# First feed-forward of a two-layer model: two routed experts for each token instead of all eight

## The chip, the cores and the metric

The kernel runs on one core of a Trainium2 chip. Its time is the device time of one execution in microseconds (us). TensorE (PE) multiplies, VectorE (DVE) and ScalarE (ACT) work elementwise, GpSimd (POOL) works elementwise and issues the indirect DMAs, SyncE (SP) issues the plain DMAs. In the rows, PEld is PE's weight load, PEclk the clock that TensorE was granted as a share of 2.4 GHz (0.50 is 1.2 GHz).

## What is computed

2048 tokens of width 256 pass through an embedding with a correction, attention, the first feed-forward, a second attention and a second feed-forward. The change touches the first feed-forward alone:

```python
def _L0_ffn_ref(x, gate_w, gate_b, sw1, sb1, sw2, sb2, w1, b1, w2, b2):
    t = x.reshape(-1, Dm)                                   # 2048 x 256, normalized
    shared = _gelu(t @ sw1 + sb1) @ sw2 + sb2               # 256 -> 256 -> 256
    probs = jax.nn.softmax(t @ gate_w + gate_b, axis=-1)    # 8 experts
    topk_p, topk_i = jax.lax.top_k(probs, K)                # K = 2
    combine = jnp.zeros((T, E), t.dtype).at[jnp.arange(T)[:, None], topk_i].set(topk_p)
    h = _gelu(jnp.einsum('td,edf->etf', t, w1) + b1[:, None, :])
    y = jnp.einsum('etf,efd->etd', h, w2) + b2[:, None, :]
    routed = jnp.einsum('te,etd->td', combine, y)
    return (routed + shared).reshape(Bb, Ss, Dm)
```

`combine` holds two nonzero weights for each token, so six of its eight experts contribute zero.

## The kernel before, in words

Tokens lie in 16 slots of 128 rows; `h` (128 x 16 x 256) stays on the chip through all stages. The stages run one after the other, each ended by a barrier. An operand of full precision is cut in a high and a low part (ACT writes `hi`, another engine `lo` = value - `hi`), and `accumulate` with `three` (lines 60 to 69) multiplies it in three passes.

`build_ffn0` (line 702) first normalizes: `Norm` (line 302) has DVE write `xn` for a slot (line 337), PE turn it (line 361), ACT copy `x_hi` (line 351) and DVE write `x_lo` (line 342). Then it runs nine experts over all 2048 tokens: number 0 is the shared one, with weight 1 in column 0 of `combine`, 1 to 8 are the routed ones. For an expert and each of four chunks `cc` of 512 tokens, `hidden` (line 795) makes 2 x 6 matmuls of 512 columns, ACT applies Gelu twice (lines 870 and 873), DVE writes `hid_lo` (line 951), `output` (line 806) makes 24 matmuls of 256 columns, and DVE adds `p_y` times the token's weight into `h` (line 993). The two weight buffers are loaded by SP an expert ahead, cut by ACT (line 859) and by DVE (line 944; that of expert 0 by POOL, line 775). The gate's 64 small matmuls (lines 788 and 790) and the choice of the two best (`gate_part`, line 909) lie inside expert 0. `turn_combine` (line 821) and `weigh_b2` (line 828) add the output biases in experts 7 and 8. `Stats.rows` (line 289) takes the row statistics for the next stage.

An expert's loop body is the same whatever the gate chose. Three stages of this kernel already use indirect DMA on POOL: the embedding fetches its rows with it (lines 197 and 199), the second feed-forward fetches rows (line 1670) and adds results to the output rows (line 1679).

## Time and profile before

| | us |
|---|---|
| median of 3 runs | 1542.78 (1542.22 to 1545.0) |
| profiled execution, its own time | 1544.8 |
| span of the profiled execution | 1543.0 |
| first feed-forward, first instruction to last statistics | 409.1 to 653.3 |

PE is busy for 92% of the span, DVE for 61%, ACT for 44% and POOL for 27%. In a row of the timeline stand the start, the duration, engine and line, operation and tiles, the count, and in brackets the idle time before it with what ended it. Matmul durations overlap, so PE's pace is read from start to start.

### The profile page before, as it was taken

To read this page: it belongs to the slowest core of one execution; us is meant where nothing else is said; L and a number is where in the kernel's file an instruction comes from. 1 tells how busy PE (TensorE), PEld (TensorE's weight loads), DVE (VectorE), ACT (ScalarE), POOL (GpSimd) and SP (SyncE) were. 2 spreads that over 40 slices of the span, in tenths; PEclk is the share of its full clock that TensorE was granted. 3 is DMA by queue.
4 is the path that set the end of the run, shared out by engine and by line. 5 is a ranking of instruction groups with operands and counts; after the bars stand their busy time and mean duration, and the time that the engine had idled before them with its cause. 6 is when DMAs were issued, how large, how long until landed. Compare 5 with 4: busy or idle time off the path is not lost. (4 is left out here: it accounts for less than half of the span.)

```text
span 1543.0 us, 26826 instructions
## 1 busy us (share of the span) xinstructions
PE 1425.4 (92%) x9582; PEld 1239.9 (80%) x9582; DVE 936.7 (61%) x1987; ACT 678.7 (44%) x1193; POOL 421.7 (27%) x347
## 2 busy tenths in 40 slices
PE   6899999999699999889999962999999999999996
PEld 5589999998489999667888852888888888888885
DVE  3647878889856655666787874455444454444442
ACT  2334444444354555223444532454445455444542
POOL 6300000000000000040000004466656666556653
PEclk9799999999799999969999985999999999999998
DMA  2200000000101000010000032354444555444532
GB/s 59 89 8 15 8 15 7 0 1 1 43 14 29 27 14 0 2 55 8 2 1 1 2 125 101 84 102 103 103 97 96 111 117 115 105 95 99 102 58 28
DMA packets 41505, 78.77 MB, mean 51 GB/s; under 512 B 7625, under 2 KB 28626, under 8 KB 39250
## 3 DMA queue, kind: packets, MB, share of 16 engines
q0 software_dynamic: 25856, 35.68, 13.3%
q1 hardware_dynamic: 15570, 42.05, 8.6%
q8 instruction: 49, 0.80, 0.2%
q14 instruction: 30, 0.25, 0.1%
HBM read 56.73 MB, written 20.97 MB: 50 GB/s over the span
## 5 line engine op out<-in xcount | busy, mean ns | idle before, releaser
L1679 POOL DMA_INDIRECT out<-f_y,f_slot_i x128 | 212.1, 1657 | 196.7 <-ACT f_y L1781 176.3
L68 PE MATMUL f_p_y<-f_w_hi,f_hid_hi 128*128 128x256 f32 x800 | 232.1, 290 | 1.3 <-DVE all_h L993 1.3
L68 PE MATMUL f_p_y<-f_w_hi,f_hid_lo 128*128 128x256 f32 x800 | 225.3, 282 | 0.0
L68 PE MATMUL f_p_y<-f_w_lo,f_hid_hi 128*128 128x256 f32 x800 | 225.3, 282 | 0.0
L68 PEld LDWEIGHTS f_p_y<-f_w_hi,f_hid_hi 128*128 128x128 f32 x800 | 151.7, 190 | 8.9 <-issue 2.1
L68 PEld LDWEIGHTS f_p_y<-f_w_hi,f_hid_lo 128*128 128x128 f32 x800 | 153.2, 191 | 0.0
L68 PEld LDWEIGHTS f_p_y<-f_w_lo,f_hid_hi 128*128 128x128 f32 x800 | 152.1, 190 | 1.2
L1820 DVE TENSOR_TENSOR f_hid<-f_p_value,f_silu 128x512 f32<-128x512 f32 x128 | 88.3, 690 | 105.5 <-PE f_p_value L68 105.5
L1670 POOL DMA_INDIRECT f_rows<-xn_rows,f_slot_i x128 | 136.6, 1067 | 53.5 <-issue 35.0
L1772 ACT CAST f_hid_hi<-f_hid 128x512 fp32r<-128x512 f32 x128 | 79.4, 621 | 154.3 <-DVE f_hid L1820 154.3
L1825 DVE TENSOR_TENSOR f_hid_lo<-f_hid,f_hid_hi 128x512 fp32r<-128x512 f32 x128 | 89.0, 695 | 69.3 <-ACT f_hid_hi L1772 66.5
L870 ACT ACTIVATE f_hid<-f_p_hid,f_b_now 128x512 f32<-128x512 f32 x72 | 49.6, 689 | 101.2 <-PE f_p_hid L68 99.7
L1781 ACT ACTIVATE f_y<-f_p_y,f_weight 128x256 f32<-128x256 f32 x128 | 53.7, 473 | 88.7 <-issue 48.1
L1424 DVE TENSOR_TENSOR f_w_lo<-f_w,f_w_hi 128x1024 fp32r<-128x1024 f32 x45 | 55.1, 1225 | 61.0 <-ACT f_w_hi L1419 61.0
L951 DVE TENSOR_TENSOR f_hid_lo<-f_hid,f_hid_hi 128x512 fp32r<-128x512 f32 x72 | 49.7, 692 | 69.7 <-ACT f_hid_hi L873 69.7
L1767 ACT ACTIVATE f_silu<-f_p_gate 128x512 f32<-128x512 f32 x128 | 76.0, 594 | 33.8 <-PE f_p_gate L68 32.8
L771 POOL MEMSET f_combine<- 128x16 f32 x1 | 0.1, 126 | 329.4 <-POOLq L116 329.4
L993 DVE SCALAR_TENSOR_TENSOR all_h<-f_p_y,f_combine,all_h 128x256 f32<-128x256 f32 x144 | 62.7, 478 | 19.3 <-PE f_p_y L68 17.6
L1219 PE MATMUL a_p_o<-a_v,a_prob_t 128*128 128x68 f32 x512 | 66.1, 272 | 4.7 <-DVE a_o L1344 4.4
L1219 PEld LDWEIGHTS a_p_o<-a_v,a_prob_t 128*128 128x128 f32 x512 | 62.1, 191 | 9.4 <-issue 9.3
L593 ACT COPY a_prob_t<-a_p_t 128x512 f32<-128x512 f32 x64 | 37.3, 584 | 71.4 <-PE a_p_t L539 71.3
L548 PE MATMUL a_p_o<-a_v,a_prob_t 128*128 128x65 f32 (+1 forms) x512 | 64.8, 270 | 4.0 <-DVE a_o L672 4.0
(295 smaller groups left out, 3792.5 us busy)
## 6 DMA issues: line engine op xcount, KB each, us to landing
f_w<-in_f_w SPq DMA_DIRECT2D x16, 1024.0 KB, 5.3
f_w<-in_f_w SPq DMA_DIRECT2D x16, 512.0 KB, 5.4
f_w_raw<-in_f_w SPq DMA_DIRECT2D x9, 512.0 KB, 3.6
a_w_raw<-in_a_w SPq DMA_DIRECT2D x8, 256.0 KB, 2.6
out<-all_h SPq DMA_DIRECT2D x1, 2048.0 KB, 12.2
xn_rows<-router_ln_xn SPq DMA_DIRECT2D x4, 512.0 KB, 8.0
f_rows<-xn_rows,f_slot_i POOLq DMA_INDIRECT x128, 3.0
out<-f_y,f_slot_i POOLq DMA_INDIRECT x128, 3.9
```

Of the source, the lines that this page charges most:

```text
L68: mm = pe.matmul(out, lhs, rhs, start=first and n == 0, stop=last and n == len(pairs) - 1)
L548: mm = pe.matmul(p_o[:, n * VW0:(n + 1) * VW0], prob_t[jj % 2][:, n, :], vs[:, 4 * (jj // 2) + n, 2 * vp + jj % 2, :], start=True, stop=True)
L993: dve.scalar_tensor_tensor(h[:, s, :], p_y[t // 2][:, (t % 2) * F:(t % 2 + 1) * F], weight, h[:, s, :], ALU.mult, ALU.add).then_inc(y_adde ...
L1219: mm = pe.matmul(p_o[:, n * HG * VW1:(n + 1) * HG * VW1], prob_t[(g - 3) % 2][:, n, :], v[:, 4 * b + n, head - head % HG:head - head % HG ...
L1424: dve.tensor_tensor(lo, raw, hi.bitcast(F32), ALU.subtract).then_inc(self.lo_ok, 1)
L1670: pool.indirect_dma_start(out=rows[cc][:, q, :], out_offset=None, in_=rows_d, in_offset=slots(e, HALF * cc + q)).then_inc(rows_in[cc], 16)
L1679: pool.indirect_dma_start(out=out_rows, out_offset=slots(e, b), in_=y[cc][:, q, :], in_offset=None, compute_op=ALU.add).then_inc(added[b], 16)
L1767: act.activation(silu[f % 2][:], p_gate[f % 2][:], ACT.Silu).then_inc(silu_ok, 1)
L1772: act.copy(hid_hi[:, f, :], hid[f % 2][:]).then_inc(hid_hi_ok, 1)
L1781: act.activation(y[cc][:, q, :], p_y[q % (HALF - 1)][:, 0:F], ACT.Copy, scale=weight[par][:, HALF * cc + q:HALF * cc + q + 1]).then_inc(y_ ...
L1820: dve.tensor_tensor(hid[f % 2][:], p_value[f % 2][:], silu[f % 2][:], ALU.mult)\
L1825: dve.tensor_tensor(hid_lo[:, f, :], hid[f % 2][:], hid_hi[:, f, :].bitcast(F32), ALU.subtract).then_inc(hid_lo_ok, 1)
```

## The change

Only the shared expert still runs over all tokens. While it does, each token's two largest logits are chosen on DVE (`hot`, a 0/1 table for expert, choice and slot), counted on PE with a triangular matrix (`count_places`), and turned into a place: the 4096 (token, choice) pairs are sorted by expert, each expert's part rounded up to 128, which gives 39 tiles whatever the choice. `lanes` and `make_table` invert the places into two lists of row numbers for each tile, `take_i` and `give_i`, and `expert_i` holds each tile's expert. The weights of all nine experts are cut up front and stay on the chip; POOL writes every `w_lo`. The normalized rows are stored to DRAM (`xn_d`).

Then 39 tiles run through a pipeline of four steps on PE (`turn`, `expand`, `turn_hidden`, `reduce`), each engine in its own fixed order. POOL fetches a tile's 128 rows of 1 KB and scatters its 128 results to a new DRAM tensor `y_rows`. PE and DVE load the tile's expert from `expert_i` into a register (`value_load`), and the weight operands of 12 matmuls and the bias row are addressed through it. After the last scatter SP loads `y_rows` back in order of tokens (8 x 512 KB), and DVE adds them into `h` with the two softmax weights. The whole is unrolled. Left out below are the allocations, the constants that POOL writes at the start (12 small instructions, ahead of `gate_lo`), 15 DVE instructions of 128 x 128 for the choice, 16 of at most 128 x 256 for the places, and the unchanged parts.

```diff
+PICKS = 2
+NT = PICKS * T // P + E0 - 1
+Y_ROWS = PICKS * T + NT * P
...
+def build_ffn0(nc, c, h, stats, gate_d, gate_b_d, w_d, b1_d, b1r_d, b2_d, xn_d, y_d):
...
+    J = PICKS * S
+    QUARTER = J // 4
+    TABLE = NT + NT % 2
+    DEEP, AHEAD = 4, 6
...
+        def pipeline(steps):
+            for i in range(NT + len(steps) - 1):
+                for n, step in enumerate(steps):
+                    if 0 <= i - n < NT:
+                        step(i - n)
...
+            def load(e):
                 wait(sync, w_lo_ok, e - 1)
                 sync.dma_start(w_raw[e % 2][:], w_d[e]).then_inc(w_in[e % 2], 16)
...
+            def store(i):
+                sync.wait_ge(norm.xn_ok, 4 * i + 4)
+                sync.dma_start(xn_d[4 * i:4 * i + 4].rearrange("s b f -> b s f"), norm.xn[:, 4 * i:4 * i + 4, :])\
+                    .then_inc(xn_stored, 16)
...
+            sync.dma_start(gate[:], gate_d).then_inc(gate_in, 16)
+            load(0)
+            load(1)
+            for dst, src in ((gate_b[:], gate_b_d[0:1].partition_broadcast(P)), (b1[:], b1_d[:, 0, :]),
+                             (b2[:], b2_d), (b1_rows[:, 1:NE, :], b1r_d.partition_broadcast(P))):
+                sync.dma_start(dst, src).then_inc(small_in, 16)
+            store(0)
+            load(2)
+            store(1)
+            load(3)
+            store(2)
+            store(3)
+            for e in range(4, NE):
+                load(e)
+            for i in range(DEEP):
+                sync.wait_ge(given[i], 16 * len(range(i, NT, DEEP)))
+            for i in range(CH):
+                for k in range(PICKS):
...
+                    sync.dma_start(dst, src).then_inc(back_in[i], 16)
...
             pool.wait_ge(gate_hi_ok, 1)
             pool.tensor_tensor(gate_lo, gate[:], gate_hi.bitcast(F32), ALU.subtract).then_inc(gate_lo_ok, 1)
...
+            for e in range(NE):
+                pool.wait_ge(w_hi_ok, e + 1)
+                pool.tensor_tensor(w_lo[:, :, :, e, :], w_raw[e % 2][:], w_hi[:, :, :, e, :].bitcast(F32), ALU.subtract)\
+                    .then_inc(w_lo_ok, 1)
+            pool.wait_ge(xn_stored, 16 * CH)
+            pool.wait_ge(take_ok, 1)
...
+            def gather(t):
+                wait(pool, turned, t - AHEAD + 1)
+                pool.indirect_dma_start(out=rows[t % AHEAD][:], out_offset=None, in_=rows_d,
...
+                    .then_inc(rows_in[t % AHEAD], 16)
...
+            def scatter(t):
+                pool.wait_ge(y_ok, t + 1)
...
+                pool.indirect_dma_start(out=y_rows, in_=y[t % DEEP][:], in_offset=None,
...
+                    .then_inc(given[t % DEEP], 16)
+            for t in range(AHEAD - 1):
+                gather(t)
+            for t in range(NT):
+                if t + AHEAD - 1 < NT:
+                    gather(t + AHEAD - 1)
+                scatter(t)
...
+            def count_places():
+                pe.wait_ge(hot_ok, PICKS)
...
+            def make_table():
+                pe.wait_ge(norm.lo_ok, S)
+                for j in range(J):
+                    if j % QUARTER == 0:
+                        pe.wait_ge(lane_ok, j // QUARTER + 1)
+                        pe.wait_ge(tile_ok, j // QUARTER + 1)
+                    mm = pe.matmul(p_tab[:, 0:TABLE], lane[:, j, :], tile_v[:, j, :], start=j == 0, stop=j == J - 1)
+                mm.then_inc(table_made, 1)
...
+            def beside(s):
+                if s >= 3:
+                    gate_logits(s - 3)
+            norm.tensor(pe, beside)
+            for s in range(S - 3, S):
+                gate_logits(s)
+            for cc in range(2):
+                for m in range(K):
+                    hidden(cc, m)
+            count_places()
+            for cc in range(4):
+                output(cc)
+                if cc < 2:
+                    for m in range(K):
+                        hidden(cc + 2, m)
+            make_table()
+            turn_combine()
+            weigh_b2()
+            expert = {}
...
+            def turn(t):
+                expert[t] = pe.value_load(expert_i[0:1, t:t + 1], min_val=1, max_val=E0)
+                pe.wait_ge(rows_in[t % AHEAD], used(AHEAD, t))
...
+                wait(pe, xt_lo_ok, t - 1)
+                for k in range(K):
+                    mm = pe.transpose(p_x[t % 2][:, k * P:(k + 1) * P], rows[t % AHEAD][:, k * P:(k + 1) * P],
+                                      c["ident"][:])
+                mm.then_inc(turned, 1)
...
+            def expand(t):
+                pe.wait_ge(xt_lo_ok, t + 1)
...
+                wait(pe, act1_ok, t - 1)
+                accumulate(pe, p_h[t % 2][:, 0:F], [t3 for k in range(K) for t3 in three(
+                    xt_hi[t % 2][:, k, :], xt_lo[t % 2][:, k, :],
+                    w_hi[:, 0, k, bass.ds(expert[t], 1), :].squeeze(1),
+                    w_lo[:, 0, k, bass.ds(expert[t], 1), :].squeeze(1))]).then_inc(made1, 1)
+            def turn_hidden(t):
+                pe.wait_ge(act1_ok, t + 1)
...
+                wait(pe, ht_lo_ok, t - 1)
...
+                mm.then_inc(turned1, 1)
+            def reduce(t):
+                pe.wait_ge(ht_lo_ok, t + 1)
...
+                wait(pe, y_ok, t - 1)
+                accumulate(pe, p_y[t % 2][:, 0:F], [t3 for k in range(K) for t3 in three(
+                    ht_hi[t % 2][:, k, :], ht_lo[t % 2][:, k, :],
...
+                    w_lo[:, 1, k, bass.ds(expert[t], 1), :].squeeze(1))]).then_inc(made2, 1)
...
+            pipeline((turn, expand, turn_hidden, reduce))
...
+            def beside(s):
+                if s == 1:
...
+                if s in (4, 7, 12):
+                    cut((4, 7, 12).index(s))
+            norm.scalar(act, beside)
+            act.wait_ge(small_in, 64)
+            gelu(0)
+            cut(3)
+            gelu(1)
+            cut(4)
+            gelu(2)
+            cut(5)
+            gelu(3)
+            for e in range(6, NE):
+                cut(e)
+            act.wait_ge(top_ok, 2)
...
+            def gelu_rows(t):
+                act.wait_ge(biased, t + 1)
+                act.activation(act1[t % 2][:], act1[t % 2][:], ACT.Gelu).then_inc(act1_ok, 1)
...
+            def copy_y(t):
+                act.wait_ge(made2, t + 1)
+                wait(act, given[t % DEEP], used(DEEP, t) - 16)
+                act.copy(y[t % DEEP][:], p_y[t % 2][:, 0:F]).then_inc(y_ok, 1)
...
+            pipeline((cut_rows, gelu_rows, cut_hidden, copy_y))
...
+            def lanes(i):
...
+                dve.tensor_tensor(lane[:, cols, :], c["iota_p"][:].unsqueeze(1).to_broadcast([P, QUARTER, P]),
...
+            add_y(0)
+            cut_hid(1)
+            cut_hid(2)
+            lanes(0)
...
+            dve.tensor_scalar_add(expert_i[:], of_tile[:], 1.0).then_inc(expert_ok, 1)
+            add_y(1)
+            cut_hid(3)
+            lanes(1)
+            add_y(2)
+            lanes(2)
+            lanes(3)
+            dve.wait_ge(table_made, 1)
+            chain(dve.tensor_copy(second[:], p_tab[:, 0:TABLE]))
+            chain(dve.scalar_tensor_tensor(size[:], second[:], -1.0, second[:], ALU.mult, ALU.max))
+            dve.tensor_scalar(take_i[:], size[:], -1.0, 0.0, ALU.add, ALU.max).then_inc(take_ok, 1)
...
+            add_y(3)
...
+            dve.wait_ge(exped, 2)
...
+            dve.tensor_tensor(routed, routed, pick[:], ALU.add).then_inc(combine_ok, 1)
+            dve.wait_ge(y_added, 8)
+            for i in range(S // 2):
...
+            def cut_rows(t):
+                expert[t] = dve.value_load(expert_i[0:1, t:t + 1], min_val=1, max_val=E0)
+                dve.wait_ge(xt_hi_ok, t + 1)
...
+            def add_b1(t):
+                dve.wait_ge(made1, t + 1)
+                wait(dve, turned1, t - 1)
+                dve.tensor_tensor(act1[t % 2][:], p_h[t % 2][:, 0:F], b1_rows[:, bass.ds(expert[t], 1), :].squeeze(1), ALU.add)\
...
+            for i in range(CH):
+                dve.wait_ge(back_in[i], 16 * PICKS)
...
+                        dve.scalar_tensor_tensor(h[:, s, :], src[:, s, :], weight[k][:, s:s + 1], h[:, s, :],
+                                                 ALU.mult, ALU.add).then_inc(back_added, 1)
+                for s in range(4 * i, 4 * i + 4):
+                    dve.wait_ge(back_added, 8 * i + 5 + s % 4)
                     stats.rows(dve, s)
```

## Rows read from the trace of the kernel before

**Rows 1.** Page: the span and the count of instructions
```profile
span 1543.0 us, 26826 instructions
```

**Rows 2.** Busy time by stretches of the stage: engines, granted clock, DMA share, GB/s
```profile
409.00:425.00 16.00, 10.27 (x33) 5.02 (x33) 12.77 (x34) 9.05 (x22) 2.69 (x3) 0.50 0.33 102
453.00:624.00 171.00, 169.70 (x1082) 153.39 (x1080) 104.46 (x244) 86.46 (x140) 0.00 (x0) 1.00 0.05 16
409.00:653.50 244.50, 233.01 (x1440) 205.42 (x1440) 149.81 (x359) 113.75 (x189) 2.69 (x3) 0.95 0.07 20
```

**Rows 3.** Timeline of DVE: the weight cuts of two experts in a row
```profile
534.62 1.22 DVE L944 TENSOR_TENSOR f_w_lo<-f_w_raw,f_w_hi 128x1024 fp32r<-128x1024 f32 x1
557.11 1.22 DVE L944 TENSOR_TENSOR f_w_lo<-f_w_raw,f_w_hi 128x1024 fp32r<-128x1024 f32 x1
```

**Rows 4.** Timeline of the normalization: POOL's cut and DVE beside it; ACT to DVE
```profile
416.76 2.34 POOL L775 TENSOR_TENSOR f_w_lo<-f_w_raw,f_w_hi 128x1024 fp32r<-128x1024 f32 x1 [3.00 <-ACT f_w_hi L859]
...
417.42 1.83 DVE L337 TENSOR_SCALAR f_ln_xn<-all_h,all_mv,f_ln_rstd 128x256 f32<-128x256 f32 x1
...
419.51 0.40 DVE L337 TENSOR_SCALAR f_ln_xn<-all_h,all_mv,f_ln_rstd 128x256 f32<-128x256 f32 x1
...
420.03 0.37 ACT L351 CAST f_x_hi<-f_p_misc 128x256 fp32r<-128x256 f32 x1 [2.33 <-PE f_p_misc L361]
...
420.49 0.41 DVE L342 TENSOR_TENSOR f_x_lo<-f_p_misc,f_x_hi 128x256 fp32r<-128x256 f32 x1
...
424.36 0.42 DVE L342 TENSOR_TENSOR f_x_lo<-f_p_hid,f_x_hi 128x256 fp32r<-128x256 f32 x1 [0.23 <-ACT f_x_hi L351]
```

**Rows 5.** Timeline of PE: two of the gate's matmuls
```profile
432.59 0.26 PE L788 MATMUL f_p_misc<-f_gate_cut,f_x_hi 128*128 128x16 f32 x1
432.70 0.25 PE L790 MATMUL f_p_misc<-f_gate_cut,f_x_lo 128*128 128x8 f32 x1
```

**Rows 6.** Timeline of DVE: two 128 x 128 steps of the choice
```profile
448.66 0.29 DVE L916 TENSOR_TENSOR f_logit<-f_p_misc,f_logit 128x128 f32<-128x128 f32 x1
448.98 0.29 DVE L917 TENSOR_REDUCE f_row<-f_logit 128x16 f32<-128x128 f32 x1
```

**Rows 7.** Groups by line in the stage: busy us, mean ns
```profile
L951 DVE TENSOR_TENSOR f_hid_lo<-f_hid,f_hid_hi 128x512 fp32r<-128x512 f32 x72 | 49.7, 692 | 69.7 <-ACT f_hid_hi L873 69.7
L859 ACT CAST f_w_hi<-f_w_raw 128x1024 fp32r<-128x1024 f32 x9 | 9.4, 1048 | 0.0
L291 DVE BATCH_NORM_STATS2 all_stats<-all_h 128x6 f32<-128x256 f32 x16 | 6.3, 398 | 0.0
```

**Rows 8.** Timeline: a quarter of the bias matmuls on PE; four weighted adds on DVE
```profile
622.30 1.99 PE L834 MATMUL f_p_misc<-f_b,f_combine_t 9*128 9x256 f32 x8
...
600.11 1.83 DVE L993 SCALAR_TENSOR_TENSOR all_h<-f_p_y,f_combine,all_h 128x256 f32<-128x256 f32 x4
```

**Rows 9.** Timeline of POOL in the second feed-forward: an accumulating scatter, a gather
```profile
1002.26 1.56 POOL L1679 DMA_INDIRECT out<-f_y,f_slot_i  x1 [0.30 <-issue]
...
1008.87 0.94 POOL L1670 DMA_INDIRECT f_rows<-xn_rows,f_slot_i  x1 [0.30 <-issue]
```

**Rows 10.** Busy time by stretches: embedding, second attention's start, second feed-forward's start
```profile
15.00:45.00 30.00, 28.40 (x143) 22.23 (x142) 17.02 (x64) 9.07 (x25) 22.69 (x25) 1.00 0.19 53
675.00:680.00 5.00, 5.00 (x25) 5.00 (x25) 0.69 (x1) 0.00 (x0) 5.00 (x8) 0.50 0.00 0
915.00:930.00 15.00, 14.55 (x80) 11.03 (x80) 8.76 (x26) 9.57 (x20) 1.29 (x2) 0.86 0.97 326
```

**Rows 11.** DMA issues: count, KB each, median us from issue to landing
```profile
xn_rows<-router_ln_xn SPq DMA_DIRECT2D x4, 512.0 KB, 8.0
out<-f_y,f_slot_i POOLq DMA_INDIRECT x128, 3.9
tok_dom<-in_dmap,tok_ids POOLq DMA_INDIRECT x16, 2.3
```

**Rows 12.** Waits in the stage: us in total, times, longest; sequencer's own time before PEld
```profile
PEld f_p_y L68 <- issue: 2.1, 5, 0.8
```

More of the change, by code:

```diff
@@ new lines, in build_ffn0 @@
+        late = ctx.enter_context(ExitStack())
+        lt = Space(nc, late, "f0b")
+        lane = lt.sb("lane", [P, J, P], F32R)
+        rows = [lt.sb(f"rows{i}", [P, F]) for i in range(AHEAD)]
+        xt_hi = [lt.sb(f"xt_hi{i}", [P, K, P], F32R) for i in range(2)]
+        xt_lo = [lt.sb(f"xt_lo{i}", [P, K, P], F32R) for i in range(2)]
+        act1 = [lt.sb(f"act1{i}", [P, F]) for i in range(2)]
+        ht_hi = [lt.sb(f"ht_hi{i}", [P, K, P], F32R) for i in range(2)]
+        ht_lo = [lt.sb(f"ht_lo{i}", [P, K, P], F32R) for i in range(2)]
@@ new lines, in gelu @@
+            def gelu(cc):
+                for m in range(K):
+                    act.wait_ge(hid_made, 2 * cc + m + 1)
+                    wait(act, hid_lo_ok, 2 * cc + m - 3)
+                    act.activation(hid[cc % 2][:, m, :], p_hid[cc % 2][m][:], ACT.Gelu, bias=b1[:, m:m + 1])\
+                        .then_inc(hid_ok, 1)
+                    wait(act, y_made, 2 * cc - 2)
+                    act.activation(hid_hi[cc % 2][:, m, :], p_hid[cc % 2][m][:], ACT.Gelu, bias=b1[:, m:m + 1])\
+                        .then_inc(hid_hi_ok, 1)
@@ L903, in _, with cut_hid, add_y @@
+            pipeline((cut_rows, gelu_rows, cut_hidden, copy_y))
         @block.vector
         def _(dve):
+            def cut_hid(cc):
+                for m in range(K):
+                    dve.wait_ge(hid_hi_ok, 2 * cc + m + 1)
+                    dve.tensor_tensor(hid_lo[cc % 2][:, m, :], hid[cc % 2][:, m, :],
+                                      hid_hi[cc % 2][:, m, :].bitcast(F32), ALU.subtract).then_inc(hid_lo_ok, 1)
+            def add_y(cc):
+                for b in range(2):
+                    s = 4 * cc + 2 * b
+                    dve.wait_ge(y_made, 2 * cc + b + 1)
+                    dve.tensor_tensor(h[:, s:s + 2, :], h[:, s:s + 2, :],
+                                      p_y[b][:].rearrange("p (t f) -> p t f", t=2), ALU.add).then_inc(y_added, 1)
@@ L1000, in _ @@
-            cut_hidden(0, 0)
-            run(dve, expert)
-            rows_after(3)
+            chain = Chain(dve, choice)
+            dve.wait_ge(logits_made, 1)
+            dve.wait_ge(small_in, 64)
+            dve.wait_ge(const_ok, 8)
+            made = p_gate[:, 0:S * 2 * E0].rearrange("p (s z e) -> p s z e", z=2, e=E0)
+            chain(dve.tensor_tensor(logit[:], made[:, :, 0, :], gate_b[:].unsqueeze(1).to_broadcast(wide), ALU.add))
+            chain(dve.tensor_tensor(logit[:], made[:, :, 1, :], logit[:], ALU.add))
@@ new lines, in _ @@
+            chain(dve.tensor_single_scalar(empty[:], size[:], 0.0, op=ALU.is_equal))
+            chain(dve.tensor_tensor(empty[:], empty[:], spare[:], ALU.mult))
+            chain(dve.scalar_tensor_tensor(second[:], size[:], -1.0, second[:], ALU.add, ALU.add))
+            dve.tensor_tensor(give_i[:], second[:], empty[:], ALU.add).then_inc(give_ok, 1)
+            add_y(3)
+            dve.wait_ge(exped, 2)
+            chain(dve.tensor_reduce(row[:], shifted[:], axis=X, op=ALU.add))
+            chain(dve.reciprocal(weight[0][:], row[:]))
```

449 lines of the change are left out of this document (240 added, 209 removed).

## Prediction

> **What bounds the kernel now.** I read the page for the span first [rows 1], then the busy time of the first feed-forward cut into stretches, because a change in one stage is worth what that stage's own bound gives. The stage lasts 244.5 us, from 409.0 to 653.5, with PE busy for 233.0 of them and DVE for 149.8; in the steady middle, 453 to 624, PE is busy for 169.7 of 171 us at the full clock [rows 2]. So PE's stream of matmuls sets the pace there. One expert's period is 557.11 - 534.62 = 22.49 us [rows 3]. An expert is 4 chunks of 12 matmuls with 512 columns and 24 with 256, that is 192 times 256 columns, so 256 columns cost 22.49 / 192 = 0.117 us. Only the beginning is different: during the normalization PE runs at half the clock, and DVE, busy for 12.8 of 16 us, leads [rows 2].
>
> **What is removed.** Eight expert periods, 8 x 22.49 = 180 us, all of it on the path. Everything that stood beside them goes along and gives nothing more. What comes in their place is a serial preparation (before, the choice hid inside expert 0), a pipeline of 39 tiles, and a serial way back.
>
> **Preparation, to the first routed tile.** I follow DVE, which has most of it.
> - Normalization. It ends at 424.8 now, with the last `x_lo` [rows 4]. Three ACT weight cuts of 1.05 us [rows 7] now stand between its copies, where one stood. POOL's cut of 2.34 us held a DVE `xn` for 1.83 instead of 0.40 us [rows 4]; one or two more of these fall here, 1.4 us each. PE also gets the gate's 64 matmuls, 0.11 us each at the full clock [rows 5] and up to twice that here. I take 5 us for all of it, between 2 and 10: 430.
> - Choice: 15 steps at 448.98 - 448.66 = 0.32 us [rows 6] are 4.8, with one hold by POOL 1.4: 436. PE makes the first 24 matmuls of the shared expert beside it.
> - Places: 2 x 0.69 for `cut_hid(0)` [rows 7], 16 steps at about 0.3, a hold: 444.
> - Three `add_y` (two adds of 512 columns, about 1.3 each), three `cut_hid` (1.4), four `lanes` (a 128 x 1024 instruction of 1.22 [rows 3] and two of about 0.42), three small ones: 17.4 us. I add 2 us for the last Gelu and two holds: 466. PE's 22.5 us for the shared expert lie beside this.
> - Table read, `take_i`, `give_i`, `add_y(3)`, weights: about 16 small steps, 5.5 us: 471.5.
> - `turn_combine` 2.5 and `weigh_b2` 4 x 1.99 = 8.0 us [rows 8] on PE. PE will have idled since about 455, and after such an idle stretch it has half the clock, as in the first row of [rows 2]; I add 4 us: 486.
>
> POOL's nine weight cuts are 9 x 2.34 = 21 us, ACT issues their first halves between Gelus, and I get the last near 465, before the table: they delay the gathers little. On SP's queue four stores of `xn` (512 KB, 8.0 us to land [rows 11]) now stand among the weight loads, each behind a wait for its rows; the last is issued at the end of the normalization and is wanted by the gathers some 35 us later, and the loads behind it wait for POOL's cuts anyway, so I charge nothing. The preparation is then 77 us. Without holds, gate or clock losses it would be 62; with the upper end of each, 92.
>
> The holds have a page behind them. The Trainium skill, "SBUF — State Buffer", section "Who interferes with whom", says that a VectorE instruction with two SBUF inputs blocks against a GpSimd one that reads SBUF, whichever is second, for the whole instruction. The row of 1.83 us agrees for a one-input instruction of VectorE; if every one of the eight added cuts held DVE for its full 2.34 us, the sum would be some 8 us later by that rule, an estimate.
>
> **The 39 tiles.** Three engines could set the pace.
> - PE: 12 matmuls of 256 columns and 4 transposes, priced as high, 16 x 0.117 = 1.87 us. Each tile adds a register load and addresses made from it. No row shows one. The nearest row below is PE's own sequencer at a loop's turn, 2.1 us in 5 times, 0.4 each [rows 12]; nothing can be gained, so the lower end is 0. The upper end is a small fetch through memory, 2.3 us to landing [rows 11]. A register is set by an engine's sequencer, as at the loop's turn, so I take 0.4: 2.3 us, with 1.9 and 4.2 as ends.
> - POOL: a gather is 0.94 + 0.30 = 1.24 us, an accumulating scatter 1.56 + 0.30 = 1.86 [rows 9]. The new scatter doesn't accumulate; between 1.24 and 1.86 I take 1.4, nearer the gather, which also only copies. Together 2.65 us. The embedding, one such pair a token slot, is paced by POOL: busy for 22.7 of 30 us without the 0.30 gaps, PE at the full clock [rows 10].
> - DVE and ACT hand each tile to and fro: `xt_lo`, `add_b1`, Gelu, `ht_hi`, `ht_lo` at 0.41 to 0.46 us a link [rows 4] make 2.1, with the register load on DVE 2.5.
>
> So POOL leads with 2.65 us. The first tile needs about 7 us through its four steps. Then 33 steps with a gather are 87.5 us, and the last six without one go at PE's 2.3, 13.8 us: 486 + 108.3 = 594.3. POOL's five early gathers lie under the bias work. `copy_y` waits for the scatter four tiles back; four steps are 10.6 us against a landing of 3.9 [rows 11], so that wait costs nothing unless the landing nearly triples.
>
> The Trainium skill, "DMA: Bandwidth & Descriptors", section "Latency and other measured facts", gives about 600 ns as the floor of a register load. Taken instead of 0.4 it would put PE at 2.5 us a tile, still under POOL, an estimate.
>
> **The way back.** The last scatter lands 3.9 us after its issue [rows 11]: 598. SP waits for all of them, then loads 4.2 MB. A store of 512 KB in 1 KB rows took 8.0 us to land among others [rows 11], while that stretch moved 326 GB/s [rows 10], at which two loads (1 MB) take 3.2 us; I take 6 for the first pair: 604. All eight take some 13 us at that rate, less than DVE's work, four times (8 adds of 1.83 / 4 = 0.46 [rows 8] and 4 statistics of 0.40 [rows 7]) = 4 x 5.3 = 21 us. End: 625. PE is idle here; the next stage begins at half the clock already before the change [rows 10], so I charge nothing for that.
>
> **Sum.** 653.5 - 625 = 28.5 us saved. Against the profiled execution's own 1544.8 us that is 1516.3. The median of the runs shown, 1542.78, lies 2.0 us below that execution, so I forecast 1514.3 us.
>
> **Rivals.**
> - Slower: register loads and addresses pace PE. Twelve matmuls of a tile take their address from a register just loaded. The break-even is a pace of about 2.65 + 28.5 / 39 = 3.4 us, a register cost of 1.5. At 1.8 a tile takes 3.7 us, and the tiles 33 x 1.05 + 6 x 1.4 = 43 us longer: 1557. For it: the upper end 2.3; against it: the loop turns of 0.4 [rows 12]. 0.18.
> - The clock falls, as PE waits for POOL. A PE busy for 5 of 5 us was at 0.50 after a slack stretch [rows 10]. At half the clock a tile takes 3.75 + 0.4, 33 x 1.5 + 6 x 1.85 = 61 us more in all; but PE is then busy throughout, and in the embedding it kept the full clock. With half of the tiles so: 1544, no change. 0.08.
> - The preparation takes its upper 92 us, because POOL's cuts hold DVE and each late DVE step holds PE and then ACT's next cut: 1529. 0.14.
> - The preparation takes 62 us and a scatter costs as little as a gather, 33 x 0.16 = 5 us less: 1494. 0.12.
>
> **How the numbers follow.** The forecast has 0.48, with 1500 to 1530 as its own range. About 0.2% is what a measurement of this kernel can tell from no change. Faster: 0.48 + 0.14 + 0.12, and a quarter of the clock's case, less 0.06 for the tails of the first two, 0.70. No change: 0.04, from the clock's case and the register's lower part. Slower: the register's 0.18, the rest of the clock's, and the tails, 0.26. The range goes from the short case less 4, 1490, to the register's price, 1558; the rest of the slow cases is left out.
>
> **What would show it.** In the changed kernel's timeline: the first routed transpose near 486 and the start-to-start of `expand`'s first matmuls near 2.65 us show the two large terms. POOL without gaps but the 0.30 says that it leads; PE or DVE idle for "issue" before the transposes says that the register load does. A scatter's mean tells its price. Granted clock by stretches between 486 and 600 settles the clock. The last scatter to the last statistics should be about 30 us, with DVE dense in the last 21. The prediction is wrong above all if the pace is off: 0.5 us a tile is 20 us.

## The result, and the profile after

| | before | after |
|---|---|---|
| median of 4 runs each, side by side | 1543.59 us (1542.22 to 1545.0) | 1525.14 us (1523.18 to 1526.91) |
| ratio, 95% interval | | 0.988 [0.9862, 0.9898] |
| profiled execution, its own time | 1544.8 us | 1523.18 us |
| first feed-forward, first instruction to last statistics | 409.1 to 653.3 | 409.4 to 632.3 |

The change is 1.2% faster: 18.5 us by the medians, 21.6 us between the two profiled executions, 21 of them in this stage. The forecast was 28.5 us saved and 1514.3 us. The page's span, which answers to [rows 1]:

```profile
span 1521.3 us, 26215 instructions
```

The busy time by stretches answers to [rows 2]: the normalization, the choice, the rest of the preparation, the 39 tiles, the way back, and the whole stage. The columns are as there: PE, PEld, DVE, ACT, POOL, PEclk, DMA share, GB/s.

```profile
409.00:425.00 16.00, 12.90 (x64) 12.48 (x64) 12.81 (x29) 7.71 (x17) 6.82 (x15) 0.50 0.73 238
425.00:437.00 12.00, 12.00 (x49) 10.90 (x48) 6.81 (x19) 4.62 (x8) 2.36 (x1) 0.53 0.51 168
437.00:499.00 62.00, 42.99 (x217) 35.69 (x216) 44.30 (x72) 18.53 (x28) 20.90 (x12) 0.74 0.16 47
499.00:605.00 106.00, 85.25 (x623) 77.17 (x622) 49.42 (x118) 52.59 (x157) 70.02 (x72) 0.96 0.28 88
605.00:632.50 27.50, 0.00 (x0) 0.00 (x0) 19.12 (x64) 0.00 (x0) 0.68 (x1) 0.54 0.50 162
...
409.00:632.50 223.50, 153.15 (x946) 136.24 (x946) 132.46 (x299) 83.45 (x209) 100.78 (x100) 0.79 0.32 101
```

PE was busy for 233.0 of 244.5 us of the stage; now it is for 153.2 of 223.5. So 80 us of PE's time are gone on balance and 21 us of the stage's: PE no longer sets the stage. The steps of the prediction can be dated in the timeline of the changed kernel (start, duration, engine and line, operation, count, idle time before it with what ended it):

```profile
429.08 0.42 DVE L345 TENSOR_TENSOR f_x_lo<-f_p_hid,f_x_hi 128x256 fp32r<-128x256 f32 x1 [0.77 <-ACT f_x_hi L356]
431.89 0.29 DVE L1130 TENSOR_TENSOR f_logit<-f_p_gate,f_gate_b 128x128 f32<-128x128 f32 x1 [2.38 <-PE f_p_gate L917]
...
439.93 0.42 DVE L1150 COPY f_total<-f_p_gate 128x256 f32<-128x256 f32 x1 [0.78 <-PE f_p_gate L948]
...
450.67 0.19 DVE L1166 TENSOR_TENSOR f_high<-f_place,f_low 128x32 f32<-128x32 f32 x1
...
480.45 0.99 POOL L887 DMA_INDIRECT f0b_rows<-xn_rows,f_take_i  x1 [7.96 <-DVE f_take_i L1200]
...
483.41 0.29 DVE L1218 TENSOR_TENSOR f_combine<-f_combine,f_pick 128x128 f32<-128x128 f32 x1
...
498.51 1.11 PE L1008 MATMUL f_p_hid<-all_ident,f0b_rows 128*128 128x128 f32 x4
...
507.54 1.01 POOL L895 DMA_INDIRECT y_rows<-f0b_y,f_give_i  x1 [19.82 <-ACT f0b_y L1104]
508.85 0.99 POOL L887 DMA_INDIRECT f0b_rows<-xn_rows,f_take_i  x1 [0.30 <-issue]
510.15 0.99 POOL L895 DMA_INDIRECT y_rows<-f0b_y,f_give_i  x1 [0.31 <-issue]
511.44 0.98 POOL L887 DMA_INDIRECT f0b_rows<-xn_rows,f_take_i  x1 [0.30 <-issue]
...
511.68 0.44 PE L1008 MATMUL f_p_hid<-all_ident,f0b_rows 128*128 128x128 f32 x2 [0.70 <-DMA f0b_rows<-xn_rows,f_take_i]
...
604.71 0.97 POOL L895 DMA_INDIRECT y_rows<-f0b_y,f_give_i  x1 [0.30 <-issue]
...
607.26 0.38 SPq L850 DMA_DIRECT2D f_x_hi<-y_rows  x1
...
613.20 1.67 DVE L1255 SCALAR_TENSOR_TENSOR all_h<-f_x_hi,f_weight,all_h 128x256 f32<-128x256 f32 x4 [10.89 <-DMA f_x_lo<-y_rows]
...
632.03 0.29 DVE L302 BATCH_NORM_AGGREGATE all_mv<-all_stats 128x2 f32<-128x6 f32 x2
```

| | forecast | measured |
|---|---|---|
| last `x_lo`; logits ready | 430 | 429.5; 431.9 |
| places done | 444 | 450.9 |
| weights done (`combine`) | 471.5 | 483.7 |
| first routed transposes | 486 | 498.5 |
| last scatter issued | 594.3 | 604.7 |
| last statistics | 625 | 632.3 |

The loss against the forecast arises between the logits and `combine`: 10 to 12 us. After that every step takes about what was forecast or less: the bias 14.8 us (14.5), the tiles 106.2 (108.3), the way back 27.6 (30.7). The rest of the text asks what made the preparation long, and whether POOL does lead the tiles.

The most conspicuous rows of the preparation are DVE instructions that take far longer than others of their size, each beside one of POOL's weight cuts:

```profile
440.39 2.00 DVE L1151 TENSOR_TENSOR_SCAN f_count<-f_run_on,f_total 128x256 f32<-128x256 f32 x1
442.69 2.39 POOL L879 TENSOR_TENSOR f_w_lo<-f_w_raw,f_w_hi 128x1024 fp32r<-128x1024 f32 x1 [0.85 <-ACT f_w_hi L1050]
442.83 2.28 DVE L1155 CAST f_room<-f_room_i 128x8 f32<-128x8 int32 x1
447.83 2.34 POOL L879 TENSOR_TENSOR f_w_lo<-f_w_raw,f_w_hi 128x1024 fp32r<-128x1024 f32 x1 [2.74 <-ACT f_w_hi L1050]
448.01 2.19 DVE L1163 CAST f_place_i<-f_place 128x32 int32<-128x32 f32 x1
463.19 3.40 DVE L1175 TENSOR_TENSOR f0b_lane<-all_iota_p,f_low 128x1024 fp32r<-128x1024 f32 x1
...
472.76 1.21 DVE L1175 TENSOR_TENSOR f0b_lane<-all_iota_p,f_low 128x1024 fp32r<-128x1024 f32 x1
```

The cast of 8 columns begins at 442.83 and ends at 445.11; POOL's cut ends at 445.08. The second cast ends at 450.20, its cut at 450.17. The same lane step takes 3.40 us once and 1.21 without a cut beside it.

### The profile page after: what moved, and what is told of

It is laid out like the page before. It is cut to its first block and busy times, and to the rows that moved or that the text cites. A ratio compares the mean times of both kernels' runs of the same rounds, so it can differ in the third digit from the quotient of the medians.

```text
span 1521.3 us, 26215 instructions
## 1 busy us (share of the span) xinstructions
PE 1344.6 (88%) x9088; PEld 1169.7 (77%) x9088; DVE 919.2 (60%) x1927; ACT 648.5 (43%) x1213; POOL 519.7 (34%) x444
## 5 line engine op out<-in xcount | busy, mean ns | idle before, releaser
L71 PE MATMUL f_p_y<-f_w_hi,f_hid_hi 128*128 128x256 f32 x512 | 149.4, 292 | 0.0
L71 PE MATMUL f_p_y<-f_w_lo,f_hid_hi 128*128 128x256 f32 x512 | 143.3, 280 | 0.0
L71 PE MATMUL f_p_y<-f_w_hi,f_hid_lo 128*128 128x256 f32 x512 | 143.2, 280 | 0.0
L2082 DVE TENSOR_TENSOR f_hid_lo<-f_hid,f_hid_hi 128x512 fp32r<-128x512 f32 x128 | 88.9, 694 | 69.3 <-ACT f_hid_hi L2029 66.5
L71 PEld LDWEIGHTS f_p_y<-f_w_hi,f_hid_hi 128*128 128x128 f32 x512 | 96.2, 188 | 4.3 <-ACT f_y L2038 1.4
L71 PEld LDWEIGHTS f_p_y<-f_w_hi,f_hid_lo 128*128 128x128 f32 x512 | 97.5, 190 | 0.0
L71 PEld LDWEIGHTS f_p_y<-f_w_lo,f_hid_hi 128*128 128x128 f32 x512 | 96.4, 188 | 0.0
L1476 PEld LDWEIGHTS a_p_o<-a_v,a_prob_t 128*128 128x128 f32 x512 | 62.1, 191 | 9.4 <-issue 9.3
L609 ACT ACTIVATE a_prob<-a_prob 128x512 f32<-128x512 f32 x64 | 40.5, 632 | 62.9 <-DVE a_prob L666 62.5
L553 PEld LDWEIGHTS a_p_o<-a_v,a_prob_t 128*128 128x128 f32 x512 | 62.2, 192 | 5.7 <-issue 5.7
```

The lines of the kernel that those rows point to most:

```text
L71: mm = pe.matmul(out, lhs, rhs, start=first and n == 0, stop=last and n == len(pairs) - 1)
L553: mm = pe.matmul(p_o[:, n * VW0:(n + 1) * VW0], prob_t[jj % 2][:, n, :], vs[:, 4 * (jj // 2) + n, 2 * vp + jj % 2, :], start=True, stop=True)
L609: act.activation(prob[j % 4][:], prob[j % 4][:], ACT.Exp, scale=float(D0) ** -0.5)\
L1476: mm = pe.matmul(p_o[:, n * HG * VW1:(n + 1) * HG * VW1], prob_t[(g - 3) % 2][:, n, :], v[:, 4 * b + n, head - head % HG:head - head % HG ...
L2082: dve.tensor_tensor(hid_lo[:, f, :], hid[f % 2][:], hid_hi[:, f, :].bitcast(F32), ALU.subtract).then_inc(hid_lo_ok, 1)
```

## The experiments

In all of them the times of the stage are read against the changed kernel's: first gather 480.45, first routed transposes 498.51, first and last scatter 507.54 and 604.71, last statistics 632.0 (where the row starts). They are those of one profiled execution each, and executions of one kernel lie up to 9.6 us apart. The experiments stand in three groups with their own runs of the kernel before, with medians of 1543.2 us (the first four), 1544.1 (the next three and the last) and 1547.8 (PE kept busy, cuts in quarters); between groups the ratios compare, not the times.

**Without POOL's cuts of the routed weights.**

```diff
-            for e in range(NE):
+            for e in range(1):
                 pool.wait_ge(w_hi_ok, e + 1)
...
                     w_hi[:, 0, k, bass.ds(expert[t], 1), :].squeeze(1),
-                    w_lo[:, 0, k, bass.ds(expert[t], 1), :].squeeze(1))])
+                    w_hi[:, 0, k, bass.ds(expert[t], 1), :].squeeze(1))])
```

> Left out: the low parts of the eight routed experts' weights (POOL's cuts 1 to 8); the routed matmuls take the high part in their place, so PE, ACT and the loads do the same work, and a weight buffer is free once ACT has cut it. Theory (POOL's cuts hold DVE, and DVE is on the path): the two casts in the places (2.28 and 2.19 us) fall to 0.2, the three long steps of the lanes (3.40, 2.62 and 2.58) to 1.2, 0.5 and 0.5, the scan (2.00) to between 0.5 and 2.0; the first routed transposes come 10 to 12 us earlier, near 488 instead of 499, and the stage ends as much earlier. Rival (these steps are long by themselves, or DVE's gain turns into a wait for PE or ACT): the steps keep their times, or the first routed transposes move by less than 3 us.

1511.4 us, ratio to before 0.9793 [0.9774, 0.9813]. Timeline of DVE, POOL and PE:

```profile
440.50 0.69 DVE L1152 TENSOR_TENSOR_SCAN f_count<-f_run_on,f_total 128x256 f32<-128x256 f32 x1
...
441.64 0.17 DVE L1156 CAST f_room<-f_room_i 128x8 f32<-128x8 int32 x1
...
444.74 0.18 DVE L1164 CAST f_place_i<-f_place 128x32 int32<-128x32 f32 x1
...
456.40 1.22 DVE L1176 TENSOR_TENSOR f0b_lane<-all_iota_p,f_low 128x1024 fp32r<-128x1024 f32 x1
...
466.78 0.99 POOL L888 DMA_INDIRECT f0b_rows<-xn_rows,f_take_i  x1 [47.64 <-DVE f_take_i L1201]
...
494.12 1.01 POOL L896 DMA_INDIRECT y_rows<-f0b_y,f_give_i  x1 [20.06 <-ACT f0b_y L1105]
```

The theory holds, and more clearly than its numbers: the casts take 0.17 and 0.18, the scan 0.69, the lane steps 1.22 and 0.48. The first gather comes 13.7 us and the first scatter 13.4 us earlier. Against these durations, six steps of the changed kernel were too long by 1.3 (scan), 2.1 and 2.0 (casts), 2.2, 2.1 and 2.1 (lanes), 11.8 us in all: one for each of POOL's six cuts after the normalization. Most of the remaining 1.9 us are waits: DVE waits 1.6 us less for PE and ACT between the choice and the table. The normalization did not change (its last `x_lo` ends at 429.3 instead of 429.5), though two of POOL's three cuts there are gone. The stage ends only 9.7 us earlier: the tiles took 4.2 us longer here, with PE waiting for rows up to 2.8 us at a time, where a gather took as much as 5.1 us to land (median 2.8).

**The bias behind the tiles.**

```diff
             make_table()
-            turn_combine()
-            weigh_b2()
...
             pipeline((turn, expand, turn_hidden, reduce))
+            pe.wait_ge(xt_lo_ok, NT)
+            pe.wait_ge(biased, NT)
+            turn_combine()
+            weigh_b2()
```

> The whole of the output bias (turn_combine, weigh_b2 and DVE's eight adds) is moved behind the 39 tiles, with the same results. Theory (the bias stands alone on the path between the table and the first tile, 484 to 499, with PE at half the clock, while behind the tiles DVE waits 8 us for the rows that come back): the first routed transposes come near 484 instead of 499, the last scatter near 590 instead of 605; the bias then takes PE 10.5 us at the full clock and is added by about 601, and the rows land near 598: the stage ends 10 to 13 us earlier, near 620. Rival (the tiles can't start earlier, since the gathers or the weights are late, or the bias costs the same at its new place): less than 4 us.

1514.28 us, ratio 0.982 [0.9803, 0.9836].

```profile
481.97 0.69 PE L1006 MATMUL f_p_hid<-all_ident,f0b_rows 128*128 128x128 f32 x2 [4.34 <-DMA f0b_rows<-xn_rows,f_take_i]
...
586.37 0.97 POOL L895 DMA_INDIRECT y_rows<-f0b_y,f_give_i  x1 [0.30 <-issue]
...
597.54 0.69 DVE L1245 TENSOR_TENSOR all_h<-all_h,f_p_hid 128x512 f32<-128x512 f32 x1 [1.02 <-PE f_p_hid L975]
598.26 1.67 DVE L1256 SCALAR_TENSOR_TENSOR all_h<-f_x_hi,f_weight,all_h 128x256 f32<-128x256 f32 x4
```

The first routed transposes come 16.5 us earlier (1.35 of it in the gathers already), the last scatter 18.3 and the last statistics, at 617.1, 14.9: the bias gives back 3.4 us, because its last adds (598.2) now end after the rows have landed. Theory confirmed: the bias was wholly on the path.

**Rows without gathers, and constant experts.** Two runs tell what PE could do by itself.

```diff
+            for t in range(NT):
+                wait(sync, turned, t - AHEAD + 1)
+                sync.dma_start(rows[t % AHEAD][:], rows_d[t % S * P:(t % S + 1) * P, :]).then_inc(rows_in[t % AHEAD], 16)
...
             for t in range(NT):
-                if t + AHEAD - 1 < NT:
-                    gather(t + AHEAD - 1)
                 scatter(t)
```

> The gathers by indirect DMA are left out; SP loads 128 consecutive rows for each tile in their place (so the rows are not those the tile should have). POOL issues the scatters alone, 1.28 us a tile. Theory (POOL leads at 2.57 us a tile, PE could go at 2.27): the pace falls to 2.25 to 2.35 us, PE has no gaps before the transposes but the register load's, and the first to the last scatter takes 86 to 89 us instead of 97.2. Rival 1 (PE with the register load leads anyway): it stays within 2 us of 97. Rival 2 (the hand-overs between ACT and DVE lead once POOL doesn't): 2.4 to 2.5 us, 91 to 95.

```diff
-                expert[t] = pe.value_load(expert_i[0:1, t:t + 1], min_val=1, max_val=E0)
+                expert[t] = 1 + t * E0 // NT
```

> As in the run with consecutive rows loaded by SP, and the register loads are left out on PE and on DVE: each tile's expert is a constant written into the instructions (so some tiles have another expert's weights). Against that run the difference is the price of the register load with its addresses, where PE leads. The prediction's value, 0.4 us a tile: the pace falls to 1.87 to 1.95 us, 38 steps in 71 to 74 us. If what is seen in the trace is all of it (PE idle for 0.17 and its weight load for 0.34 a tile, partly the same time): 0.2 to 0.35 less than there. Rival (another engine leads by then, ACT and DVE at 2.1 to 2.5 us): no change.

1505.65 us (0.9756 [0.9737, 0.9776]) and 1503.65 us (0.9743 [0.9724, 0.9763]). The busy time in the same stretch of 20 us, in three rows: with the gathers left out, with the register loads left out too, and in the changed kernel:

```profile
540.00:560.00 20.00, 19.77 (x151) 17.74 (x150) 11.17 (x29) 11.04 (x36) 9.29 (x10) 1.00 0.39 125
```

```profile
540.00:560.00 20.00, 20.00 (x159) 18.40 (x158) 11.46 (x30) 12.16 (x40) 9.22 (x11) 1.00 0.42 130
```

```profile
540.00:560.00 20.00, 16.03 (x115) 15.05 (x116) 8.86 (x22) 9.33 (x29) 14.51 (x15) 0.91 0.31 99
```

Without gathers the first to the last scatter takes 79.8 us instead of 97.2, with most steps at 2.14 to 2.16; with constant experts 75.4, at 2.04 or 2.05. So PE wants 2.15 us for a tile, and 0.10 of it is the register load. POOL's pair wanted 2.61 and 2.59 in the four POOL rows above (510.15 - 507.54, 511.44 - 508.85) and 2.57 or 2.58 in most steps after them. The theory that POOL leads is confirmed with more room than expected (79.8 against 86 to 89). Of the register's price, the low estimate is still above what was seen: what PE shows as idle, 0.17, and its weight load's 0.34, mostly overlap other work.

**Sixteen row buffers.**

```diff
-    DEEP, AHEAD = 4, 6
+    DEEP, AHEAD = 4, 16
...
-        rows = [lt.sb(f"rows{i}", [P, F]) for i in range(AHEAD)]
+        spare_rows = x_lo[:].bitcast(F32).rearrange("p k (s f) -> p (k s) f", f=F)
+        rows = [spare_rows[:, i, :] for i in range(AHEAD)]
```

> Sixteen row buffers in place of six (laid into x_lo, which nothing reads by then), so that POOL issues 15 gathers ahead of the first scatter instead of 5; the same results. Theory (POOL's total of 78 indirect DMAs at 1.28 us, 100 us, is the bound only because it stands idle for 20 us between its first gathers and the first scatter; and with five ahead a gather is issued two tiles before its rows are used, so that PE waits for the landing): the 24 gathers that are left cost 24 x 2.57 + 15 x 1.28 = 81 us of POOL, PE with 2.15 us a tile takes 82; the last scatter comes near 590 instead of 604.7, PE waits for rows in fewer than 5 tiles, and the stage ends 12 to 15 us earlier. Rival 1 (the landing of the rows, not POOL's time, paces, whatever is issued ahead): PE goes on waiting, less than 4 us. Rival 2 (the first scatter comes later, since 15 gathers stand in front of it): first scatter after 510, and the gain is under 8 us.

1513.61 us, ratio 0.9803 [0.9787, 0.982]. First scatter 510.50, last 595.74, last statistics 622.7: 9.4 us earlier, between the theory's 12 to 15 and the second rival's bound of 8. The first to the last scatter took 85.2 us against 97.2, near the theory's 81 to 82, but began 3 us later. That is not the doing of the gathers ahead of it (16 of them by POOL's order, and 6 in the changed kernel, where the theory counted 15 and 5): the scatter waited 9.9 us for ACT, and the first routed transposes stood at 501.46, behind a bias that ran wholly at half the clock:

```profile
484.00:502.00 18.00, 18.00 (x51) 12.81 (x52) 5.24 (x8) 2.30 (x4) 12.64 (x14) 0.50 0.36 105
```

PE had come to this bias after the same wait as in the changed kernel; here and there:

```profile
484.00 3.58 PE L966 MATMUL f_p_hid<-all_ident,f_combine 128*9 128x128 f32 x16 [4.78 <-DVE f_combine L1219]
```

```profile
483.76 3.58 PE L965 MATMUL f_p_hid<-all_ident,f_combine 128*9 128x128 f32 x16 [4.79 <-DVE f_combine L1218]
```

Yet the bias took 17.5 us here and 14.8 there, where the clock rose for part of it (0.87 from 488 to 492). Why it rose there and not here stays open.

PE has no wait for rows left between 502 and 590 (the changed kernel had 28, 17.8 us). While gathers remained the steps were still 2.58; after the last one they fell to 1.28, then to PE's 2.15. So the rows' landing did not set the pace, as the first rival had it; POOL's own time did, and POOL's idle 20 us before the first scatter is where to hide it.

**The order on DVE.**

```diff
             cut_hid(0)
+            cut_hid(1)
+            add_y(0)
             dve.wait_ge(counted, 1)
...
-            add_y(0)
-            cut_hid(1)
             cut_hid(2)
```

> DVE makes cut_hid(1) and add_y(0) ahead of the places instead of behind them, with the same results. PE then doesn't stand idle from 445.4 to 453.4. Theory (DVE's own stream with its holds sets the preparation, so the order within it gives nothing): PE's wait of 7.9 us goes to under 3, but the first routed transposes stay within 2 us of 499. Rival (PE's idle time and the half clock after it lengthen the preparation, through the late Gelus and ACT's late weight cuts): the transposes come 4 to 8 us earlier.

1518.15 us, ratio 0.9834 [0.9814, 0.9853]. The theory falls: the first routed transposes come at 493.14, 5.4 us earlier, and the first gather at 475.00. That is the rival's size, though only in part by its mechanism:

```profile
440.11 2.43 DVE L1113 TENSOR_TENSOR f0a_hid_lo<-f0a_hid,f0a_hid_hi 128x512 fp32r<-128x512 f32 x2 [1.41 <-ACT f0a_hid_hi L1059]
...
460.90 3.50 DVE L1113 TENSOR_TENSOR f0a_hid_lo<-f0a_hid,f0a_hid_hi 128x512 fp32r<-128x512 f32 x2
```

PE goes on idling, 9.3 us at another place, for `add_y`. What was saved is read on DVE. Its waits between the choice and the table fall from 6.6 us to 4.0, as the last Gelus come some 9 us sooner and nothing waits for them; the holds fall from 11.8 us to 9.6, since the scan and the second cast meet their cut when it is well under way (held for 0.6 and 1.4 us instead of 1.3 and 2.0), and a `cut_hid` that is held for 1.1 us stands in the place of the first cast with its 2.1. 0.5 us is an earlier start of the stage in this run. DVE was nearly dense, but not so dense that order gave nothing.

**The cuts on DVE.**

```diff
+            def cut_lo(e):
+                dve.wait_ge(w_hi_ok, e + 1)
+                dve.tensor_tensor(w_lo[:, :, :, e, :], w_raw[e % 2][:], w_hi[:, :, :, e, :].bitcast(F32), ALU.subtract)\
+                    .then_inc(w_lo_ok, 1)
...
-            for e in range(NE):
+            for e in range(3):
                 pool.wait_ge(w_hi_ok, e + 1)
```

> The low parts of the weights of experts 3 to 8 are cut by DVE (six instructions of 128 x 1024, put where it waited: one before the places, two before the first lanes, one after the second, one while the table is made, one after take_i), and POOL cuts only those of experts 0 to 2; the same results. Theory (POOL's cut holds DVE for up to its whole 2.4 us, DVE's own takes 1.2): without them the preparation was 13.4 us shorter; six own cuts add 6 x 1.15 = 7 us less the 3 to 4 us in which DVE waited: the first gather near 471 instead of 480.5, the first routed transposes near 490 instead of 499, the stage 6 to 10 us shorter. Rival (a new wait, for the loads of the weights, whose buffers now come free by DVE's order): less than 3 us, with ACT or DVE waiting for w_raw.

1516.93 us, ratio 0.9822 [0.9805, 0.9838]. The first gather comes at 471.59, as expected, 8.9 us earlier; the first routed transposes at 493.50 only 5.0 earlier, and the last statistics, at 625.75, 6.3. What was lost lies in the bias: 17.5 us where the changed kernel took 14.8. PE had waited 5.9 us for `combine`, then was busy without a break at half the clock (1.2 GHz):

```profile
476.00:494.00 18.00, 17.96 (x51) 12.69 (x52) 5.21 (x8) 2.30 (x4) 2.36 (x3) 0.50 0.09 26
```

**PE kept busy ahead of the bias.** To see whether the clock took those 3 us back, the same kernel with useless matmuls in PE's wait:

```diff
             make_table()
+            pe.wait_ge(hid_hi_ok, 8)
+            for i in range(14):
+                pe.matmul(p_hid[1][1][:], x_hi[:, 0, 0:P], x_hi[:, 0, 0:BANK], start=True, stop=True)
             turn_combine()
```

> The kernel with the low cuts 3 to 8 on DVE, and 14 matmuls of 512 columns added on PE between the table and the bias, where PE stood idle for 5.9 us; what they make is never used. In that kernel the bias took 17.5 us from 476.0 to 493.5, at a granted clock of 0.50 throughout; in the changed kernel 14.8 us, at 0.74 in its first half and 0.50 in its second. Theory (PE comes to the bias with half the clock because it idled, and this gave back some 3 us of what was gained): the bias begins at a clock above 0.9 and takes 11 to 14.5 us, the first routed transposes 3 to 6 us earlier, near 489. Rival (the 9-row matmuls of the bias run at half the clock whatever comes before, or the added matmuls reach beyond the idle time): 17 us or more, no gain.

```profile
476.00:484.00 8.00, 7.50 (x37) 5.22 (x37) 2.91 (x5) 2.10 (x4) 2.53 (x3) 0.89 0.26 64
484.00:494.00 10.00, 9.41 (x30) 7.33 (x29) 4.03 (x7) 2.45 (x5) 0.00 (x0) 0.50 0.00 0
```

Confirmed for the stage: the bias takes 476.2 to 489.6, 13.4 us, the first routed transposes come 3.9 us earlier and the last statistics 4.1. In the whole time the gain is not shown: 1513.68 us, 0.9781 [0.9724, 0.9839], is the median of two executions 7.5 us apart, and the interval holds the 0.9822 of the run before. The second line shows that the clock falls again within the bias, though PE has no gap there.

**POOL's cuts in quarters.**

```diff
-                pool.tensor_tensor(w_lo[:, :, :, e, :], w_raw[e % 2][:], w_hi[:, :, :, e, :].bitcast(F32), ALU.subtract)\
-                    .then_inc(w_lo_ok, 1)
+                for a in range(2):
+                    for k in range(K):
+                        last = pool.tensor_tensor(w_lo[:, a, k, e, :], w_raw[e % 2][:, a, k, :],
+                                                  w_hi[:, a, k, e, :].bitcast(F32), ALU.subtract)
+                last.then_inc(w_lo_ok, 1)
```

> POOL still makes every low weight cut, but each in four instructions of 128 x 256 instead of one of 128 x 1024; the same results. Theory (a DVE instruction that is held waits for the end of the one POOL instruction that runs, and then goes first): no DVE step is held for more than about 0.7 us, the casts of the places take under 0.9 us, the long lane steps under 2 us, and the first routed transposes come 4 to 9 us earlier than 498.5. Rival (the sum of the holds stays, since each of POOL's pieces holds the next DVE step again): holds of 0.6 us on many more steps, and the transposes within 3 us of 498.5.

1523.97 us, ratio 0.9848 [0.9819, 0.9876], by the ratio little less than the change itself (0.988). The first routed transposes come at 497.30, only 1.2 us earlier, within the rival's 3 us; on the steps theory and rival each have a part:

```profile
442.45 0.75 DVE L1157 TENSOR_SCALAR f_room_i<-f_room_i 128x8 int32<-128x8 int32 x1
443.24 0.66 DVE L1158 CAST f_room<-f_room_i 128x8 f32<-128x8 int32 x1
443.93 0.67 DVE L1159 TENSOR_TENSOR_SCAN f_ends<-f_run_on,f_room 128x8 f32<-128x8 f32 x1
444.63 0.66 DVE L1160 TENSOR_TENSOR f_begin<-f_ends,f_room 128x8 f32<-128x8 f32 x1
```

No step is held for more than 0.6 us, but one after another is: DVE and POOL take turns, one instruction each. The first gather comes 3.9 us earlier, so the holds' sum does shrink; the bias, at half the clock throughout (479.8 to 497.3), takes 2.7 of it back.

**All that helped, together.** The bias behind the tiles, the cuts 3 to 8 on DVE, and ten row buffers.

> Three edits together, with the same results: the output bias behind the tiles, the low weight cuts 3 to 8 on DVE, and ten row buffers in place of six. Theory: first gather near 471; from there POOL's 78 indirect DMAs want 78 x 1.288 = 100.5 us, so the last scatter is near 573 to 577 where before it was 604.7; PE makes the bias 10.5 us long beside the landing, and the stage ends 27 to 30 us after the last scatter, near 603: 28 us less than the changed kernel, 1492 to 1500 us in all. Rival (the gains overlap: with POOL's sum as the bound the bias and the buffers remove the same idle time): last scatter after 583, 15 us less or under.

1495.98 us (1495.5 to 1497.66), ratio to before 0.9694 [0.9677, 0.971].

```profile
469.69 0.99 POOL L887 DMA_INDIRECT f0b_rows<-xn_rows,f_take_i  x1 [41.13 <-DVE f_take_i L1212]
...
571.28 0.97 POOL L895 DMA_INDIRECT y_rows<-f0b_y,f_give_i  x1 [0.30 <-issue]
...
602.90 0.29 DVE L302 BATCH_NORM_AGGREGATE all_mv<-all_stats 128x2 f32<-128x6 f32 x2
```

From first gather to last scatter it takes 101.6 us, against 100.5 worked out from POOL's 78 instructions: here POOL hardly rests, and the gains of the three edits add up. It beats both kernels, the changed one by 29 us.

## Why the prediction was right, and where it was off

- **What is removed: right.** The whole PE stream of eight experts went; what came in its place was a preparation of 89 us, tiles of 106 and a way back of 28, against 77, 108 and 31 in the sum.
- **Normalization and choice: right in time.** 429.5 for 430, the logits 2.4 us later with the last gate matmuls. POOL's holds were not the cause: without two of its three cuts the end stayed at 429.3. That PE paced it, at a granted clock of 0.50 and with the gate's matmuls in its stream, is read from the trace alone; ACT's cuts were in every run.
- **Holds by POOL: the term that was too small.** From the choice to the weights the sum had four holds of 1.4 us, 5.6 in all; 11.8 us were measured, in six steps, and 13.7 with what they delayed. The price of a single hold came from [rows 4], where DVE met a cut that had run for 0.66 us; in this dense chain five of the six steps met their cut near its start and waited for nearly all of it, 2.0 to 2.2 us. The prediction also thought of DVE's large instructions; the ones held were mostly small. Its sentence on the Trainium skill, "SBUF — State Buffer", section "Who interferes with whom", was the better guide to the length of a hold: by that rule for eight cuts the first tile came some 8 us later than 486, near 494, an estimate; measured, 498.5. The 8 us take eight holds of 1.4 as already in the sum; with the five or six that are in it, eight of 2.34 make it 10 to 12 us later, an estimate too. Of the eight, the two cuts in the normalization cost nothing. The same section also lists copies, casts and single-input scalar instructions among those that can take the shared port pair; the trace agrees: a cast of 8 columns took 2.28 us beside a cut and 0.17 without.
- **Two waits of DVE for PE.** Without the cuts `combine` was ready at 470.0, still 4.1 us later than the forecast less its holds (471.5 - 5.6 = 465.9). DVE waits there 2.4 us for the gate's last matmuls, which the sum had within the normalization, and 2.3 us for the table's (2.7 in the changed kernel), which it had nowhere. That these two make up the 4.1 us is read from the trace alone.
- **Bias: right, 14.8 us for 14.5**, with the clock as the cause that was named. Other runs show that it was lucky: with sixteen buffers, after the same wait of PE, and with the cuts on DVE or in quarters it is 17.5, at half the clock throughout.
- **Tiles: the mechanism right, the sizes near.** POOL leads, with its 0.30 gaps as the only ones for long stretches. A scatter costs as little as a gather (0.98 + 0.30), the lower of the two ends, so the pair is 2.57, not 2.65. PE would take 2.15 rather than 2.3: the register load is 0.10, not 0.4, so the slower rival, which needed 1.5, was far off. The Trainium skill, "DMA: Bandwidth & Descriptors", section "Latency and other measured facts", has about 600 ns as a floor for a register load; as a price per tile of this kernel the measurement, 0.10, decides. The fill took 9 us instead of 7, with PEclk at 0.50 until 504. After it PE fell back to half the clock once (0.60 from 555 to 559), with PEclk at 0.96 in the mean of all tiles: the rival on the clock came true only there.
- **A wait that was not priced.** Row buffers are refilled only after the scatter six tiles back, so in the steady state PE takes a row set as soon as it lands, 2.8 us after its issue (508.85 to 511.68 above). That costs nothing while POOL leads, but a late landing (up to 4.1 us) can become a step of 2.8 to 3.5 us instead of 2.57; six such steps cost 2.5 us. Two of them, 1.3 us, lie in the stretch at half the clock, which followed the longest of these waits:

```profile
554.34 0.44 PE L1008 MATMUL f_p_hid<-all_ident,f0b_rows 128*128 128x128 f32 x2 [1.79 <-DMA f0b_rows<-xn_rows,f_take_i]
```

```profile
555.00:559.00 4.00, 4.00 (x24) 4.00 (x23) 1.91 (x5) 1.61 (x5) 2.19 (x4) 0.60 0.21 69
```

- **Way back: right, 27.6 us for 30.7**: SP began 2.55 us after the last issue, not 3.9 (the plain scatter lands sooner than the accumulating one of [rows 11]), the first pair took 6, and DVE's chunks 4.8 us rather than 5.3.
- **The sum.** 12.5 us more in the preparation, 2.1 and 3.1 less in the tiles and the way back: 7.3 us later than 625, where the last two made the miss smaller than the preparation alone would have. The rest of the 10.8 us between 1514.3 and 1525.1 is the step from a profiled execution to a median: the forecast took 2.0 us off for it, but the profiled execution of after lies 2.0 us below its median (4.0 together, and 0.4 the other way from outside the stage).

The rival that came true is the third, the preparation near its upper 92 us (it took 89), and of the fourth the half on the scatter's price; of the third, which was given 0.14, the 1529 is closer to the 1525.1 than the forecast's 1514.3, in whose own range, 1500 to 1530, the time still lies.

## What to carry to other kernels

When work is taken off the engine that bounds a stage, price the serial preparation that takes its place on the engine that makes it, and for each large GpSimd instruction beside it count one hold on a dense VectorE chain, up to nearly that instruction's length (here 2.0 of 2.4 us in the mean). Put work that only the end needs (here the bias) where an engine waits anyway, and before asking whether a queue is slow, give it more buffers, so that its idle time is used. A gain ahead of a stretch where TensorE idles can be taken back by the clock: read the granted clock of the stretch behind it.
